# A Mamba2 block with a mixture layer: the opening of each row laid out anew, and two changes of order

## Chip, cores and metric

One Trainium2 core runs the whole program. The metric is the device time of one execution in microseconds, the median of several runs.

## What is computed

The input is x, 2 rows of 512 tokens by 512 features, in 32 bits. First x + mamba2(layernorm(x)), then y + ffn(layernorm(y)), where ffn is a base product with eight low-rank experts, two chosen for each token. The Mamba2 part, which takes nearly all the time, is:

```
gate, hBC, dt = split(h @ in_proj_w.T)           # 8192, 8192 + 2*8*128, 128 columns
hBC = silu(causal_conv4(hBC) + conv_b)           # 4 taps along the tokens
hs, B, C = split(hBC); dt = softplus(dt + dt_bias); a = A * dt
# 128 heads of 64 channels, head n uses B, C of group n % 8; chunks of 128 tokens
y_diag  = ((C @ B.T) * exp(segsum(a))) @ (hs * dt)           # inside a chunk
state_c = state_{c-1} * exp(sum a) + (B * exp(tail of a)).T @ (hs * dt)
y = y_diag + (C @ state_{c-1}) * exp(cumsum a) + D * hs
out = (rmsnorm_by_group(y * silu(gate)) * norm_weight) @ out_proj_w.T
```

## The kernel before

Each product of 32-bit operands is made as three products of rounded halves (hi x hi, hi x lo, lo x hi), twelve matmuls of 128x512 for one 512-token tile. ScalarE (ACT) rounds the weights to `whi`, GpSimd (POOL) subtracts to get `wlo`; SP's queue issues every DMA, in the order in which it is written. The order on every engine is written by hand, and semaphores (`done`, `wait_ge`) tie the engines together.

A row of 512 tokens has three stages.

**Opening.** VectorE (DVE) takes the statistics of the row, GpSimd the power -1/2, VectorE writes the normalised row `xn` (which lies in the memory of `m_t`). TensorE (PE) transposes it into the four accumulators `acc`, ScalarE copies out `xhi`, VectorE subtracts `xlo`. Then comes the product for dt (into `acc[0]`) and a chain of VectorE and ScalarE for the softplus.

**B/C groups** (`bc_steps`, j = -2 to 9; each engine has a function `bc`). In step j, TensorE projects B and C of group j into one of two pairs of banks (`bank_a`, `bank_b` or `acc[2]`, `acc[3]`); it may write a pair again when the taps (`bc_conv`) of two groups ago are done. ScalarE writes tap 3 with the bias (`bc_u0`) into `u` and `u_c` (= `y1`), one buffer each; VectorE adds the other six taps (L624); ScalarE applies silu (L433). TensorE transposes B of group h = j - 2 and forms G = B.C in step j; ScalarE copies the transposes out to `b_res` (L427), VectorE copies G out to `g_res` (L639). Between these lie the dt tables: dt and a transposed, sums along the tokens (`dt_sums`, in step 1), three exponentials and a tanh on ScalarE (`dt_tables`, in step 0), and on VectorE `fade_rows` in step 1: the quotient (1 + t)/(1 - t) of the half tanh, made of two small operations, a reciprocal (L599) and a product (L601). The quotient goes to DRAM, and each tile reads it back spread over all partitions as `fade_row`.

**Tiles** (`steps`, 64 tiles of two heads). In one step, six tiles stand at different places: `tq` (weights rounded), `tp` (hs projected into `bank_a`), `ta` (taps, gate projected into `bank_c`, decay matrix), `tx` (hs transposed into `bank_c`, then fourteen scaled copies by head, L455, to `x_dec` and `x_dt`), `tb` (state and y), `tc` (output product into `acc[0..3]`). VectorE makes the decay matrix by a scan (`fall`, L668) and multiplies it with G (`mix`, L673), twice a tile; `carry` (L651) moves the state over the chunks, from ScalarE's copy of the first one (L467). GpSimd makes `wlo` when the last product of hs has ended, then `sqacc` and the low half of the output weights (L352). TensorE's order in a step is: input to the states (L916), y inside the chunks (L927), transposes (L837), y from the states (L936), output product (L951 to L953), gate, hs. After each eighth tile `join_group` adds the four accumulators, scaled, to `xacc` (L659), and the next tile's output product waits for each.

Of the kernel before, what the change touches and what calls it, by code (L numbers as in the profile page):

```python
# [14 lines left out]
def preln_mamba2_moe_kernel(nc, x_d, wmain_d, wbc_d, wdt_d, par_d, bcpar_d, head_d, wo_d,  # L15
# [28 lines left out]
    with ExitStack() as ctx:  # L44
# [67 lines left out]
        xn = m_t[:].rearrange("p q i c l -> p (q i c l)").rearrange("p (t d) -> p t d", t=NT)  # L112
# [22 lines left out]
        u_c = y1  # L135
# [11 lines left out]
        def head_column(table, tile, c, i):  # L147
# [4 lines left out]
            "x_in0 x_in1 phase "  # L152
# [64 lines left out]
        def _(sp):  # L217
            sp.dma_start(xacc[:, 0], x_d[0].rearrange("t p d -> p t d")).then_inc(s["x_in0"], 16)
# [148 lines left out]
        def _(act):  # L367
# [4 lines left out]
            for b in range(NB):  # L372
# [11 lines left out]
                def dt_tables():  # L384
# [4 lines left out]
                    v.activation(a_tok[:], chunks(acc[0]), ACT.Copy).then_inc(s["dt_tables"], 1)  # L389
                    act.wait_ge(s["dt_sums"], b * 3 + 3)  # L390
                    v.activation(exp_acs[:], bank_d[:], ACT.Exp).then_inc(s["dt_done"], 1)
                    v.activation(decay[:], chunks(acc[1]), ACT.Exp).then_inc(s["dt_done"], 1)
                    v.activation(chunk_decay[:], chunks(bank_c), ACT.Exp).then_inc(s["dt_done"], 1)

                def bc(gp, g, h, j, half):
                    if j == 0:
                        softplus()
                    if g is not None:
                        banks = BC_BANKS[j % 2]
                        for k, dst in ((0, u), (1, u_c)):  # L400

                            act.wait_ge(s["bc_pe"], (b * NG + g) * 2 + (k + 1))
                            if j >= 1:
                                act.wait_ge(s["bc_silu"], (b * NG + g) * 2 + (k - 1))
                            hp = bcpar[:, g * 2 + k, :]
                            v.activation(dst[:], banks[k][:], ACT.Identity, scale=hp[:, TAP3:TAP3 + 1],
                                         bias=hp[:, BIAS:BIAS + 1]).then_inc(s["bc_u0"], 1)
# [6 lines left out]
                    if j == 0:  # L414
                        dt_tables()

                        v.activation(sq[:], a_t[:], ACT.Tanh, scale=0.5).then_inc(s["half_tanh"], 1)
# [10 lines left out]
                    if g is not None:  # L428
                        for k, (src, dst) in enumerate(((u, hs[:, j % 2, :]), (u_c, c_res[:, g, :]))):
                            act.wait_ge(s["bc_conv"], (b * NG + g) * 6 + (k + 5))  # L430
                            if k == 0 and j >= 2:
                                act.wait_ge(s["bc_g"], b * NG + (g - 1))
                            v.activation(dst, src[:], ACT.Silu).then_inc(s["bc_silu"], 1)  # L433
# [16 lines left out]
                def by_head(out, table, tile, n):  # L450

                    for c in range(n):
                        for i in range(2):
                            ch = slice(i * HD, (i + 1) * HD)
                            last = v.activation(out[:, c, ch], bank_c[:, c * P + i * HD:c * P + (i + 1) * HD], ACT.Copy,  # L455
# [3 lines left out]
                def step(tq, tp, ta, tx, tb, tc):  # L459
                    if ta and ta.n >= 1:  # L460
# [3 lines left out]
                    if tb:  # L464

                        done(act, "state_pe", tb.i, 2, 1)
                        v.activation(state[:, 0, :], bank_c[:, 0:P], ACT.Copy).then_inc(s["state_first"], 1)  # L467
# [58 lines left out]
        def _(dve):  # L526
# [7 lines left out]
            def layernorm(m, row):  # L534

                for t in range(NT):
                    v.bn_stats(stats[:, t, :], xacc[:, row, t, :]).then_inc(s["ln_stats"], 1)
# [16 lines left out]
            dve.wait_ge(s["x_in0"], 16)  # L554
# [3 lines left out]
            for b in range(NB):  # L558
# [19 lines left out]
                chain(v.tensor_scalar(dt_t[:], acc[0][:], head[:, 0:1], None, ALU.add), 1)  # L578
# [14 lines left out]
                def fade_rows():  # L593

                    dve.wait_ge(s["half_tanh"], b + 1)
                    v.tensor_scalar(sg[:, 0, :], sq[:], -1.0, 1.0, ALU.mult, ALU.add).then_inc(s["fade_done"], 1)
                    v.tensor_scalar(sg[:, 1, :], sq[:], 1.0, None, ALU.add).then_inc(s["fade_done"], 1)
                    dve.wait_ge(s["fade_done"], b * 4 + 1)
                    v.reciprocal(chunks(fade)[:, :, 1:P], chunks(sg[:, 0, :])[:, :, 1:P]).then_inc(s["fade_done"], 1)  # L599
                    dve.wait_ge(s["fade_done"], b * 4 + 3)  # L600
                    v.tensor_tensor(chunks(fade)[:, :, 1:P], chunks(fade)[:, :, 1:P], chunks(sg[:, 1, :])[:, :, 1:P],  # L601
                                    ALU.mult).then_inc(s["fade_done"], 1)
# [11 lines left out]
                def bc(gp, g, h, j, half):  # L614
                    if g is not None:
                        banks = BC_BANKS[j % 2]
                        for lag in range(1, 4):
                            for k, dst in ((0, u), (1, u_c)):
# [9 lines left out]
                    if j == 1:  # L628
                        fade_rows()
# [4 lines left out]
                    if j == NG + 1:  # L634
# [41 lines left out]
                def step(tq, tp, ta, tx, tb, tc):  # L676
# [56 lines left out]
                    if tc and tc.g == NG - 1:  # L733
# [3 lines left out]
                        join_group(range(NT))  # L737
# [82 lines left out]
        def _(pe):  # L820
# [21 lines left out]
            for b in range(NB):  # L842
# [3 lines left out]
                pe.wait_ge(s["ln_lo"], (b + 1) * NT)  # L846
                project(acc[0], lambda k: wdt_hi[:, k, :], lambda k: wdt_lo[:, k, :]).then_inc(s["dt_pe"], 1)
# [117 lines left out]
                def step(tq, tp, ta, tx, tb, tc):  # L965
# [10 lines left out]
                    if tx:  # L976

                        if tx.n == 0:
                            pe.wait_ge(s["bc_b_done"], b * NG + NG)
                        done(pe, "silu", tx.i)  # L980
                        done(pe, "sgate", tx.i)
# [133 lines left out]
```

## Time and profile before

| | |
|---|---|
| median of 3 runs | 1713.2 us (1710.96 to 1713.94) |
| profiled execution | 1708.61 us, span 1706.7 |
| TensorE busy | 1641.2 us (96%) |
| VectorE | 1416.8 (83%) |
| ScalarE | 1099.9 (64%) |
| GpSimd | 684.3 (40%) |
| granted clock of TensorE, mean | 0.990 of full speed |

Shares are of the span. Row 0 of the input runs from 0 to about 825 us, row 1 from there to about 1647 us, then the second layer. Times in the rows below are from the start of the span.

### The profile page before, as it was taken

How to read it: one execution, taken by the hardware profiler on the slowest of the kernel's cores; microseconds unless marked ns; L12 is line 12 of the kernel's file. 1: busy time of each engine (PE TensorE's matmuls, PEld its weight loads, DVE VectorE, ACT ScalarE, POOL GpSimd, SP SyncE). 2: the span in 40 equal slices, each digit the busy share in tenths (PEclk: the TensorE clock that was granted, in tenths of full speed). 3: DMA queues.
4: the chain of work that ended last, by engine and by line, in shares of the span. 5: the costliest groups of instructions: out<-in, count | busy, mean ns of one | idle time of the engine just before them, and what ended most of it. 6: DMA issues, size and time to landing. Idle time of an engine off the chain costs nothing.

```text
span 1706.7 us, 29053 instructions
## 1 busy us (share of the span) xinstructions
PE 1641.2 (96%) x9720; PEld 1372.7 (80%) x9720; DVE 1416.8 (83%) x2400; ACT 1099.9 (64%) x2959; POOL 684.3 (40%) x424
## 2 busy tenths in 40 slices
PE   6989999999999999999788999999999999999977
PEld 5778888888888888887677888888888888888865
DVE  5888888888898889888678888888888888888885
ACT  4666666666667666766465666667666766666640
POOL 2324444344444444443323344434443444344330
PEclk9999999999999999999899999999999999999999
DMA  3344444444545444542124545444444444444311
GB/s 125 112 134 134 142 133 128 132 142 128 131 132 142 125 133 134 142 125 80 62 74 144 131 137 138 128 129 139 136 131 126 142 135 127 130 142 134 96 55 50
DMA packets 101507, 210.91 MB, mean 124 GB/s; under 512 B 13552, under 2 KB 30576, under 8 KB 101232
## 3 DMA queue, kind: packets, MB, share of 16 engines
q1 hardware_dynamic: 101360, 209.06, 42.0%
q8 instruction: 79, 1.29, 0.3%
q14 instruction: 68, 0.56, 0.1%
HBM read 205.87 MB, written 3.15 MB: 122 GB/s over the span
## 4 chain that ended last, share of the span: by engine, by line
PE 84%; DVE 11%; ACT 2%; issue 2%; DMA 0%; POOL 0%; POOLq 0%; DVEq 0%; ACTq 0%
PE bank_a L828 19%; PE bank_c L828 18%; PE acc L951 6%; PE acc L953 6%; PE acc L952 6%; PE bank_d L927 6%; PE bank_b L936 6%; PE bank_c L837 4%; PE acc L828 3%; PE bank_b L916 3%; DVE xacc L659 2%; DVE fall L668 2%; PE bank_c L916 1%; PE bank_b L828 1%; DVE state L651 1%
## 5 line engine op out<-in xcount | busy, mean ns | idle before, releaser
L331 POOL TENSOR_TENSOR wlo<-wraw,whi 128x1024 fp32r<-128x1024 f32 x128 | 304.3, 2377 | 803.0 <-PE bank_a L828 785.4
L668 DVE TENSOR_TENSOR_SCAN fall<-fade_row,ident 128x512 f32<-128x512 f32 x256 | 311.8, 1218 | 0.1
L610 DVE SCALAR_TENSOR_TENSOR u<-bank_a,par,u 128x511 f32<-128x511 f32 (+2 forms) x384 | 285.7, 744 | 0.3
L651 DVE SCALAR_TENSOR_TENSOR state<-state,chunk_decay,bank_b 128x64 f32<-128x64 f32 x512 | 121.0, 278 | 194.5 <-ACT state L467 189.8
L455 ACT ACTIVATE x_dec<-bank_c,decay 128x64 f32<-128x64 f32 x768 | 171.1, 322 | 95.8 <-PE bank_c L837 95.8
L455 ACT ACTIVATE x_dt<-bank_c,dt_tok 128x64 f32<-128x64 f32 x1024 | 227.6, 377 | 0.0
L828 PE MATMUL bank_a<-xhi,whi 128*128 128x512 f32 x544 | 213.3, 392 | 4.3 <-DVE y L624 4.3
L828 PE MATMUL bank_c<-xhi,whi 128*128 128x512 f32 x512 | 202.7, 396 | 11.3 <-ACT x_dt L455 11.3
L951 PE MATMUL acc<-wo_split,y_split 128*128 128x512 f32 x512 | 211.1, 412 | 1.7 <-DVE y_split L725 1.7
L828 PE MATMUL bank_a<-xhi,wlo 128*128 128x512 f32 x544 | 211.8, 389 | 0.0
L828 PE MATMUL bank_a<-xlo,whi 128*128 128x512 f32 x544 | 211.7, 389 | 0.0
L447 ACT ACTIVATE u<-bank_a,par 128x512 f32<-128x512 f32 x128 | 99.9, 780 | 158.0 <-PE bank_a L828 158.0
L828 PE MATMUL bank_c<-xlo,whi 128*128 128x512 f32 x512 | 200.7, 392 | 0.0
L828 PE MATMUL bank_c<-xhi,wlo 128*128 128x512 f32 x512 | 200.7, 392 | 0.0
L953 PE MATMUL acc<-wo_split,y_split 128*128 128x512 f32 x512 | 200.6, 392 | 0.0
L952 PE MATMUL acc<-wo_split,y_split 128*128 128x512 f32 x512 | 200.0, 391 | 0.0
L673 DVE TENSOR_TENSOR m_t<-fall,g_res 128x512 f32<-128x512 f32 x256 | 186.2, 728 | 4.5
L352 POOL TENSOR_TENSOR wo_split<-woraw,wo_split 128x512 fp32r<-128x512 f32 x128 | 165.7, 1294 | 9.9 <-ACT wo_split L471 9.9
L504 ACT ACTIVATE sg<-bank_c 128x512 f32<-128x512 f32 x128 | 76.6, 598 | 131.6 <-PE bank_c L828 131.5
L345 POOL TENSOR_TENSOR sqacc<-sqacc,sq 128x512 f32<-128x512 f32 x112 | 145.0, 1295 | 32.4 <-ACT sq L500 32.4
L927 PE MATMUL bank_d<-m_t,x_dt 128*64 128x128 f32 x2048 | 140.1, 279 | 0.0
L492 ACT ACTIVATE y_split<-yg,par 128x512 fp32r<-128x512 f32 x128 | 92.7, 724 | 71.9 <-DVE yg L713 71.9
(238 smaller groups left out, 3213.1 us busy)
## 6 DMA issues: line engine op xcount, KB each, us to landing
wraw<-in_wmain_dram SPq DMA_DIRECT2D x128, 512.0 KB, 4.0
fade_row<-fade_scratch SPq DMA_DIRECT2D x256, 256.0 KB, 4.3
woraw<-in_wo_dram SPq DMA_DIRECT2D x128, 256.0 KB, 3.0
sdo<-exp_acs_scratch SPq DMA_DIRECT2D x256, 96.0 KB, 4.1
wraw<-in_wbc_dram SPq DMA_DIRECT2D x16, 512.0 KB, 3.5
xacc<-in_x_dram SPq DMA_DIRECT2D x2, 1024.0 KB, 6.4
out_dram<-xacc SPq DMA_DIRECT2D x8, 256.0 KB, 2.0
c_res<-in_wbase_dram SPq DMA_DIRECT2D x1, 1024.0 KB, 5.5
```

The source lines that it names most:

```text
L331: v.tensor_tensor(wlo[:, tp.q].rearrange("p a k c -> p (a k c)"), wraw[:, tp.q, :], whi[:, tp.q].rearrange("p a k c -> p (a k c)").bitcast ...
L345: v.tensor_tensor(sqacc[:], sqacc[:], sq[:], ALU.add).then_inc(s["sq_acc"], 1)
L352: v.tensor_tensor(wo_split[:, tb.q, 1], woraw[:, tb.q, :], wo_split[:, tb.q, 0].bitcast(F32), ALU.subtract).then_inc(s["wo_lo"], 1)
L455: last = v.activation(out[:, c, ch], bank_c[:, c * P + i * HD:c * P + (i + 1) * HD], ACT.Copy, scale=head_column(table, tile, c, i))
L610: v.scalar_tensor_tensor(out=u[:, lag:T], in0=bank_a[:, 0:T - lag], scalar=hp[:, TAP3 - lag:TAP3 - lag + 1], in1=u[:, lag:T], op0=ALU.mult ...
L668: v.tensor_tensor_scan(fall[:, i], fade_row[:, ta.q, i], ident4[:], 0.0, ALU.mult, ALU.add)\
L673: v.tensor_tensor(m_t[:, ta.q, i], chunks(fall[:, i]), g_res[:, ta.g], ALU.mult)\
L828: last = v.matmul(out, a(k), c(k), start=start and k == 0 and j == 0, stop=stop and k == KC - 1 and j == 2)
L927: last = v.matmul(bank_d[i * HD:(i + 1) * HD, c * P:(c + 1) * P], x_dt[:, c, i * HD:(i + 1) * HD], m_t[:, tb.q, i, c, :], start=True, stop ...
L951: v.matmul(acc[t][:], yhi[:, tok], wohi, start=tc.g == 0, stop=False)
L952: v.matmul(acc[t][:], yhi[:, tok], wolo, start=False, stop=False)
L953: last = v.matmul(acc[t][:], ylo[:, tok], wohi, start=False, stop=tc.g == NG - 1)
```

## The change

- Row 0 of x comes in four transfers of one token tile each, with a semaphore each; `xn` lies in `fade_row`.
- The dt product goes to `bank_c`, and its eight matmuls with `xhi` precede the four with `xlo`.
- The taps of B and C lie in `m_t`, in two pairs of buffers (`bc_u`). ScalarE's silus of group j - 1 come in step j.
- The three exponentials and the tanh move from step 0 to step 1, behind the first taps of group 1. The quotient is spread over steps 3, 4 and 5.
- The first tile's taps come one step earlier (j = 8 in place of 9), ahead of the copies of group 6.
- Tiles 0 and 1 of a row are transposed into `acc[2]` and `acc[3]`; the waits move accordingly.
- In a tile step ScalarE copies the first state before the first tap. Half of `join_group` moves to the next step, behind the carry, except for a row's last group.

```diff
-        xn = m_t[:].rearrange("p q i c l -> p (q i c l)").rearrange("p (t d) -> p t d", t=NT)
+        xn = fade_row[:].rearrange("p q i t -> p (q i) t")
-        u_c = y1
+        def bc_u(j, k):
+            return m_t[:, j % 2, k].rearrange("p c l -> p (c l)")
+        def tr_bank(tile):
+            return acc[2 + tile.n] if tile.n < 2 else bank_c
...
-            sp.dma_start(xacc[:, 0], x_d[0].rearrange("t p d -> p t d")).then_inc(s["x_in0"], 16)
+            for t in range(NT):
+                sp.dma_start(xacc[:, 0, t, :], x_d[0, t]).then_inc(s[f"x_tile{t}"], 16)
...
+                    if j == 1:
+                        dt_exps()
...
-                    if j == NG + 1:
-                        act.wait_ge(s["bc_silu"], (b * NG + NG) * 2)
+                    gs = j - 1
+                    if 0 <= gs < NG:
+                        for k, dst in enumerate((hs[:, gs % 2, :], c_res[:, gs, :])):
+                            act.wait_ge(s["bc_conv"], (b * NG + gs) * 6 + (k + 5))
+                            if k == 0 and gs >= 2:
+                                act.wait_ge(s["bc_g"], b * NG + (gs - 1))
+                            v.activation(dst, bc_u(gs, k), ACT.Silu).then_inc(s["bc_silu"], 1)
+                    if j == NG:
                         first_tap(Tile(b, 0))
                     if h is not None:
                         act.wait_ge(s["bc_tr"], b * NG + (h + 1))
                         v.activation(b_res[:, h], chunks(B_BANKS[j % 2]), ACT.Copy).then_inc(s["bc_b_done"], 1)
-                    if g is not None:
-                        for k, (src, dst) in enumerate(((u, hs[:, j % 2, :]), (u_c, c_res[:, g, :]))):
...
                 def step(tq, tp, ta, tx, tb, tc):
+                    if tb:
+                        done(act, "state_pe", tb.i, 2, 1)
+                        v.activation(state[:, 0, :], bank_c[:, 0:P], ACT.Copy).then_inc(s["state_first"], 1)
                     if ta and ta.n >= 1:
                         done(act, "silu", ta.i - 1)
                         first_tap(ta)
...
-                    if j == 1:
-                        fade_rows()
+                    fade_rows(j)
...
-                    if j == NG + 1:
+                    if j == NG:
                         for lag in range(1, 4):
                             tap(Tile(b, 0), lag)
...
+                    if tc and tc.g == 0 and tc.n:
+                        join_group(range(NT // 2, NT))
...
-                        join_group(range(NT))
+                        join_group(range(NT if tc.n == NTILE - 1 else NT // 2))
...
-                pe.wait_ge(s["ln_lo"], (b + 1) * NT)
-                project(acc[0], lambda k: wdt_hi[:, k, :], lambda k: wdt_lo[:, k, :]).then_inc(s["dt_pe"], 1)
+                pe.wait_ge(s["ln_hi"], (b + 1) * NT)
+                for i, (w, x) in enumerate(((wdt_hi, xhi), (wdt_lo, xhi), (wdt_hi, xlo))):
+                    if i == 2:
+                        pe.wait_ge(s["ln_lo"], (b + 1) * NT)
...
                         done(pe, "silu", tx.i)
-                        done(pe, "sgate", tx.i)
-                        if tb:
+                        if tx.n >= 2:
+                            done(pe, "sgate", tx.i)
                             done(pe, "state_first", tb.i)
-                        transposes(hs[:, tx.q, :], bank_c).then_inc(s["tr_pe"], 1)
+                        transposes(hs[:, tx.q, :], tr_bank(tx)).then_inc(s["tr_pe"], 1)
...
                     if ta and ta.n:
-                        done(pe, "x_dt_done", tx.i)
+                        if tx.n >= 2:
+                            done(pe, "x_dt_done", tx.i)
+                        else:
+                            done(pe, "sgate", tx.i)
```

## Rows read from the trace of the kernel before

**Rows 1.** Busy time by stretch (us): stretch, length, each engine, TensorE clock, DMA share, GB/s.

```profile
90.00:120.00 30.00, 24.36 (x138) 19.88 (x137) 25.57 (x38) 19.50 (x60) 10.36 (x5) 0.94 0.48 138
...
400.00:500.00 100.00, 99.86 (x610) 83.85 (x609) 85.98 (x148) 69.24 (x198) 44.12 (x27) 1.00 0.50 135
```

**Rows 2.** Timeline of PE: start, duration (us), operation, idle time and releaser in brackets.

```profile
44.10 0.77 PE L828 MATMUL acc<-xhi,whi 128*128 128x512 f32 x1 [2.65 <-DVE y L624]
...
96.51 0.50 PE L828 MATMUL bank_c<-xhi,whi 128*128 128x512 f32 x1 [3.35 <-ACT x_dt L455]
...
107.59 0.50 PE L828 MATMUL bank_c<-xhi,whi 128*128 128x512 f32 x1 [2.29 <-ACT x_dt L455]
...
864.17 0.47 PE L828 MATMUL acc<-xhi,whi 128*128 128x512 f32 x1 [2.65 <-DVE y L624]
...
874.08 0.47 PE L828 MATMUL bank_a<-xhi,whi 128*128 128x512 f32 x1 [2.88 <-DVE y L624]
```

**Rows 3.** Timeline of DVE in the B/C groups of row 0.

```profile
39.92 0.75 DVE L624 SCALAR_TENSOR_TENSOR u<-acc,bcpar,u 128x511 f32<-128x511 f32 x1 [8.37 <-ACT u L406]
...
44.54 3.32 DVE L599 RECIPROCAL fade<-sg 128x508 f32<-128x508 f32 x1
...
47.90 2.02 DVE L601 TENSOR_TENSOR fade<-fade,sg 128x508 f32<-128x508 f32 x1
```

**Rows 4.** Timelines of SP, DVE, PE and POOL at the start; last, landing of x.

```profile
3.57 0.43 SPq L223 DMA_DIRECT2D xacc<-in_x_dram  x1
...
11.41 1.92 DVE L561 TENSOR_SCALAR m_t<-xacc,mean,rstd 128x512 f32<-128x512 f32 x4 [0.98 <-POOL rstd L307]
...
17.16 0.50 PE L828 MATMUL acc<-xhi,wdt_hi 128*128 128x512 f32 x1 [1.41 <-DVE xlo L565]
...
17.41 4.76 POOL L321 TENSOR_TENSOR wlo<-wraw,whi 128x1024 fp32r<-128x1024 f32 x2 [6.11 <-ACT whi L412]
...
DMA to landing us min/median/max: 5.4/6.4/7.3
```

**Rows 5.** Timeline of PE: the first gate product.

```profile
85.62 0.50 PE L828 MATMUL bank_c<-xhi,whi 128*128 128x512 f32 x1
```

**Rows 6.** Timelines of DVE and POOL in the start of the main tiles.

```profile
93.85 2.65 DVE L673 TENSOR_TENSOR m_t<-fall,g_res 128x512 f32<-128x512 f32 x1
...
96.42 2.31 DVE L610 SCALAR_TENSOR_TENSOR u<-bank_a,par,u 128x511 f32<-128x511 f32 x3
...
101.76 0.69 DVE L673 TENSOR_TENSOR m_t<-fall,g_res 128x512 f32<-128x512 f32 x1
...
92.81 3.15 POOL L331 TENSOR_TENSOR wlo<-wraw,whi 128x1024 fp32r<-128x1024 f32 x1 [8.37 <-PE bank_a L828]
...
102.33 2.37 POOL L331 TENSOR_TENSOR wlo<-wraw,whi 128x1024 fp32r<-128x1024 f32 x1 [6.38 <-PE bank_a L828]
```

**Rows 7.** Timelines of PE, DVE, ACT in a join step; last, its wait, 200 to 800.

```profile
205.65 0.38 PE L916 MATMUL bank_c<-x_dec,b_res 128*128 128x128 f32 x2
...
217.21 0.38 PE L916 MATMUL bank_c<-x_dec,b_res 128*128 128x128 f32 x2
...
207.20 0.97 DVE L651 SCALAR_TENSOR_TENSOR state<-state,chunk_decay,bank_b 128x64 f32<-128x64 f32 x4
...
216.01 0.69 DVE L673 TENSOR_TENSOR m_t<-fall,g_res 128x512 f32<-128x512 f32 x1
...
206.58 0.27 ACT L467 ACTIVATE state<-bank_c 128x128 f32<-128x128 f32 x1
...
PEld bank_b L936 <- DVE state L651: 2.6, 7, 0.4
```

**Rows 8.** Timelines of PE, DVE and POOL at the end of row 0.

```profile
811.67 0.82 PE L936 MATMUL bank_b<-c_res,state 128*128 128x128 f32 x5 [1.73 <-DVE state L651]
...
809.14 1.58 DVE L673 TENSOR_TENSOR m_t<-fall,g_res 128x512 f32<-128x512 f32 x1
...
808.79 1.38 POOL L352 TENSOR_TENSOR wo_split<-woraw,wo_split 128x512 fp32r<-128x512 f32 x1 [1.37 <-ACT wo_split L471]
```

More of the change, by code:

```diff
@@ L393, in dt_tables @@
                     v.activation(chunk_decay[:], chunks(bank_c), ACT.Exp).then_inc(s["dt_done"], 1)
+                    v.activation(sq[:], a_t[:], ACT.Tanh, scale=0.5).then_inc(s["half_tanh"], 1)
                 def bc(gp, g, h, j, half):
@@ L398, in bc @@
                     if g is not None:
[L399 to L400 removed]
+                        for k in range(2):
                             act.wait_ge(s["bc_pe"], (b * NG + g) * 2 + (k + 1))
[L403 to L404 removed]
+                            if g >= 2:
+                                act.wait_ge(s["bc_silu"], (b * NG + g - 2) * 2 + (k + 1))
                             hp = bcpar[:, g * 2 + k, :]
[L406 to L407 removed]
+                            v.activation(bc_u(j, k), BC_BANKS[j % 2][k][:], ACT.Identity,
+                                         scale=hp[:, TAP3:TAP3 + 1], bias=hp[:, BIAS:BIAS + 1]).then_inc(s["bc_u0"], 1)
                     if gp is not None:
@@ L450, in by_head @@
                 def by_head(out, table, tile, n):
+                    bank = tr_bank(tile)
                     for c in range(n):
@@ L454, in by_head @@
                             ch = slice(i * HD, (i + 1) * HD)
-                            last = v.activation(out[:, c, ch], bank_c[:, c * P + i * HD:c * P + (i + 1) * HD], ACT.Copy,
+                            last = v.activation(out[:, c, ch], bank[:, c * P + i * HD:c * P + (i + 1) * HD], ACT.Copy,
                                                 scale=head_column(table, tile, c, i))
@@ L617, in bc @@
                         for lag in range(1, 4):
-                            for k, dst in ((0, u), (1, u_c)):
+                            for k in range(2):
+                                dst = bc_u(j, k)
                                 if lag == 1:
@@ L845, in _ @@
                     transposes(xn[:, t, :], acc[t]).then_inc(s["ln_tr"], 1)
-                pe.wait_ge(s["ln_lo"], (b + 1) * NT)
-                project(acc[0], lambda k: wdt_hi[:, k, :], lambda k: wdt_lo[:, k, :]).then_inc(s["dt_pe"], 1)
+                pe.wait_ge(s["ln_hi"], (b + 1) * NT)
+                for i, (w, x) in enumerate(((wdt_hi, xhi), (wdt_lo, xhi), (wdt_hi, xlo))):
+                    if i == 2:
+                        pe.wait_ge(s["ln_lo"], (b + 1) * NT)
+                    for k in range(KC):
+                        last = v.matmul(bank_c[:], w[:, k, :], x[:, k, :], start=i == 0 and k == 0,
+                                        stop=i == 2 and k == KC - 1)
+                last.then_inc(s["dt_pe"], 1)
                 def project_hs(tp):
@@ L989, in step @@
                         if tc.n == 0:
-                            pe.wait_ge(s["bc_conv"], (b * NG + NG) * 6)
+                            done(pe, "x_dt_done", tc.i + 1)
+                            pe.wait_ge(s["bc_b_done"], b * NG + NG)
                         project_out(tc)
```

40 lines of the change are left out of this document (20 added, 20 removed).

## The prediction, on record before the change was run

> **What bounds the kernel now.** I read the table by stretch first, then TensorE's own timeline for its waits, then the other engines around each wait. In the middle of a row TensorE is busy 99.86 of 100 us at full clock while VectorE has 86 and ScalarE 69 [rows 1]: nothing hidden under it counts, and only a wait of TensorE itself can be won. The waits stand at known places: twice in each row's eight B/C groups and twice in the start of the main tiles [rows 2]. There are smaller ones where a group's output is joined [rows 7] and at the row's end [rows 8]. The clock falls too: 0.94 of full speed over the 30 us with the tile start [rows 1], 30 x 0.06 = 1.8 us lost. I cost the change as waits removed, less the waits that appear in their place.
>
> **Start of a row.** Row 0 of the activations now comes in four transfers and the statistics start on the first. They could end up to 1.9 us earlier. But VectorE waits for row 1 of x before it normalises row 0. That transfer is issued at 3.57 and its landing takes 7.3, the longer of the two: 10.9 us, against a normalisation that starts at 11.41 [rows 4]. So at most 0.5 us can come of it, and three more issues of 0.44 us stand ahead of row 1's. The bounds are +0.5 and -0.9 (all 1.3 us of issue passed on, 12.2 against 11.41). The queue has more than its bandwidth takes at that time, so I take +0.3, once. The dt product starts on the rounded half while the last low half (0.7 us) is still made; the wait of 1.41 us becomes 0.7. In row 0 the next work, group 0, needs the low weights, whose first half of 4.76 us ends at 17.41 + 2.38 = 19.8 [rows 4], 0.2 us before the product ended. So there 0.2 us is won and in row 1 0.6. Sum: **1.1 us**.
>
> **B/C groups.** TensorE waits at group 3 for the taps of group 1 and at group 4 for those of group 2 [rows 2]. Taps of group 1 start late, at 39.92 after 8.37 us of idle VectorE, because ScalarE sits in group 0's tables and exponentials before it gives group 1 its first tap [rows 3]. Those of group 2 stand behind the quotient, 3.32 us of reciprocal and 2.02 us of product up to 49.92. After the change the taps have two pairs of buffers and the exponentials follow group 1's first taps. So group 1's taps run straight behind group 0's, and from the first tap to the reciprocal is 4.6 us in the trace, two small quotient operations included. With the wait for the second projection they end near 36 us, and TensorE needs them at 44.10 - 2.65 = 41.45. The first wait goes whole. The reciprocal falls to group 4, the product to group 5. A group on TensorE is 7.0 us (874.08 - 2.88 - 864.17); taps and a copy take some 4.8 of VectorE's. So 3.3 us runs over by about 1 us, and the banks are needed only two groups later, some 3 us after the taps then end. Both quotient steps are hidden. If that cover were gone the price would be the old second wait. The exponentials wait for the same sums as before; one table load now stands before them, some 0.3 us late, and group 0's transposes have 0.9 us in hand. The scratch write of the quotient is now issued some 4 groups later but ahead of the weight halves that SP waits for anyway, 6 us before the first scan needs it. In row 1 the waits are 2.65 and 2.88 us: 5.5. In row 0 the first is followed by slow matmuls, so that the same 5.6 us is lost. Sum 2 x 5.6 = **11.2 us**.
>
> **A wait that appears.** ScalarE's copy of group 6's transposes now stands behind group 7's two activations and the first tap of tile 0. Now the copy ends just before the gate product at 85.62, which shows no wait [rows 5]: there is nothing in hand. The two activations end where they do today, so one more activation of about 0.7 us is ahead of the copy: 2 x 0.7 = **-1.4 us**. It is bounded by 0 and 2 x 1.3, since VectorE's taps also start earlier by 0.6.
>
> **Start of the tiles.** Tiles 0 and 1 are transposed into accumulators, so the gate products no longer wait for the fourteen scaled copies. The two waits of 3.35 and 2.29 us go [rows 2]. What is late next? The product behind the gate needs tile 1's taps. VectorE starts them at 96.42 because its last mix (two SBUF inputs) took 2.65 us instead of 0.69: it lies behind GpSimd's 3.15 us [rows 6]. They end at 98.73; TensorE is free at 96.51 - 3.35 + 2.7 of gate product, about 95.9. That wait is 2.8 us, in the place of 3.35. Then tile 1's last mix (at 101.76) against the next low weights: 102.33 there, 0.3 us earlier now, so 102.0. The mix is first by 0.2 us and nothing is lost. One tile later it is the other way. TensorE now comes some 3 us sooner, VectorE does not. By the same durations the scan ends at 111.2 and GpSimd starts at 110.5. So the mix waits for GpSimd (held back by the scan as at 92.81, that ends about 113.4) and ends 0.5 after it, as at 96.50; the carry of the state ends at 114.7 where TensorE wants it at 112.4. That is a new wait of 2.3 us. Gain by these places: (3.35 + 2.29 + 1.7 of slow clock + 0.1) - (2.8 + 2.3) = 2.35 us a row, **4.7** for two. Its bounds: 0.5 a row with both mixes blocked, 4.6 with neither. After waits of this size the clock fell in some cases (behind 44.10 and 107.59) and not in others (behind 874.08, behind 96.51). I expect one fall a row again: **-3.0 us**, bounded by 0 and 4.
>
> The Trainium skill ("SBUF — State Buffer", section "SBUF: two separate sides") calls the shared port pair an exclusive lock, held for the whole instruction by whichever starts first. By that rule the trace's mix and GpSimd rows are one event, and pulling TensorE ahead makes such meetings likelier; without it the start of the tiles would be worth 9.2, not 4.7.
>
> **Joins.** In 14 steps (7 in each row) the state's carry at 207.20 waits for four joins of 0.66 us, and TensorE's next product waits for the carry: 2.6 us in seven waits [rows 7]. Now two joins come first. Since the state's copy also precedes the first tap on ScalarE (it began 0.93 us after the step's start at 205.65, now about 0.43), the carry starts near 206.4 and ends before TensorE asks. The other two joins are done by 208.6; the third accumulator is asked for at about 210.0. I take 0.3 for each: **4.3 us**, bounds 0 and 14 x 0.4 = 5.6. In ordinary steps the first tap is 0.35 us later, with over 3 us in hand: 0.
>
> **End of a row.** TensorE waits 1.73 us at 811.67 for the carry, which stands behind a mix of 1.58 us that began at 809.14, behind GpSimd's start of 808.79 [rows 8]. The carries 0.5 us earlier put that mix at 808.63, ahead of GpSimd by 0.16 us; then 1.4 us a row goes: **+2.8 us**, or 0 if the 0.16 is not there.
>
> **Sum.** 1.1 + 11.2 - 1.4 + 4.7 - 3.0 + 4.3 + 2.8 = 19.7 us. The profiled execution took 1708.61 (span 1706.7 and 1.9 around it), so 1688.9. The median of the runs, 1713.2, is 4.6 above that execution; in its terms 1693.5.
>
> **Rivals.** (a) The start of the tiles meets no block, or the clock stays up: 3 to 5 us more, about 1689.5. For it: the mixes and GpSimd are within a microsecond. Against: 93.85 is already blocked. (b) The 0.16 us at the row's end isn't there: 1696.3. (c) The groups keep part of their waits, for instance since the first table load or a silu is late by more than the 0.9 us in hand: half of 11.2 is lost, about 1699. (d) The waits only move: TensorE is as late at the first output product as before since VectorE sets it. Then the joins alone count: 1713.2 - 4.3 = 1709. Against it: VectorE is idle for 8.37 us in the groups. (e) Slower: in the 14 join steps the taps come 0.5 us later and GpSimd's low weights 0.3 us earlier. The last mix started at 216.01, GpSimd about 0.25 after 217.21 [rows 7]; 1.45 us in hand become 0.65. If the joins delay VectorE by more than that, the mix waits out 2.4 us, the carry ends 4.0 us into the step instead of by 2.3, and 14 x 1.7 = 24 us and the 4.3 are lost: about 1722. It decides only beyond those 0.65 us.
>
> **Chances.** Forecast 0.40, (a) 0.20, (b) 0.18, (c) 0.13, (d) 0.04, (e) 0.05. From (a) to (c) the cases span 1689.5 to 1699; with the bounds of the start (-1.2), the joins (-4.3, +1.3) and the clock I give 1686 to 1702. What a measurement of this kernel can tell from no change is 0.2%, 3.4 us. Faster by more: 0.92, within: 0.03, slower: 0.05.
>
> **What would show it.** TensorE from group 0 to the first gate product without a wait above 0.3 us and at full clock (else (c)); a wait of about 0.7 before that gate product; one near 2.8 for tile 1's taps, with a mix of some 2.6 us ahead of it; one near 2.3 for the second tile's carry. In the join steps no wait for the carry and the last mix at 0.7 us; near the row's end a mix of 0.7 ahead of GpSimd. Normalisation of row 0 still starting within 0.5 us of 11.4. I am wrong if a buffer's reader, not VectorE, is late in the groups, or if mixes in the regular steps meet GpSimd.

## The result, and the profile after

The changed kernel takes 1689.4 us (median of 4 runs, 1687.29 to 1689.84), the kernel before 1712.6 in the same comparison (4 runs). The ratio is 0.986, interval 0.985 to 0.988: 23 us less, against a forecast of 1693.5 (1686 to 1702). The profiled execution took 1689.19 us, span 1687.3, against a span of 1706.7: 19.4 us between the two traces, where the sum of terms said 19.7. That nearness is luck: several terms were off and cancelled.

The table by stretch of the changed kernel (stretch, length, engines, TensorE clock, DMA share, GB/s):

```profile
30.00:90.00 60.00, 59.34 (x316) 49.74 (x315) 45.45 (x66) 38.57 (x58) 19.30 (x9) 1.00 0.32 102
90.00:120.00 30.00, 24.60 (x132) 20.00 (x131) 27.94 (x39) 19.30 (x60) 10.96 (x5) 0.89 0.54 151
98.00:101.00 3.00, 3.00 (x14) 2.42 (x14) 1.31 (x2) 0.45 (x2) 0.74 (x1) 0.62 0.30 102
400.00:500.00 100.00, 100.00 (x616) 84.48 (x615) 86.90 (x147) 68.42 (x192) 43.49 (x27) 1.00 0.44 134
```

The B/C groups (30 to 90 us) now hold one wait of 0.66 us (60 - 59.34) and no slow clock. The start of the tiles is no better: the same 30 us have a clock of 0.89 where it was 0.94 [rows 1]. In the middle of a row TensorE went from 99.86 to 100.00 of 100, which looks like nothing and isn't.

TensorE's timeline after: the dt product, the waits of row 0, and two starts of a step with the product from the states between them.

```profile
17.24 2.07 PE L870 MATMUL bank_c<-xhi,wdt_hi 128*128 128x512 f32 x4 [0.69 <-ACT xhi L382]
...
82.45 0.50 PE L847 MATMUL bank_c<-xhi,whi 128*128 128x512 f32 x1 [0.66 <-ACT b_res L443]
...
95.68 0.50 PE L847 MATMUL bank_a<-xhi,whi 128*128 128x512 f32 x1 [2.90 <-DVE u L626]
...
113.49 1.26 PE L961 MATMUL bank_b<-c_res,state 128*128 128x128 f32 x6 [2.49 <-DVE state L667]
...
203.21 0.38 PE L941 MATMUL bank_c<-x_dec,b_res 128*128 128x128 f32 x2
...
205.49 0.83 PE L961 MATMUL bank_b<-c_res,state 128*128 128x128 f32 x6
...
214.37 0.38 PE L941 MATMUL bank_c<-x_dec,b_res 128*128 128x128 f32 x2
...
803.00 0.94 PE L961 MATMUL bank_b<-c_res,state 128*128 128x128 f32 x6 [1.61 <-DVE state L667]
```

Against [rows 2]: the four waits in the groups are gone, and the two at the start of the tiles have changed their releaser (from ScalarE's scaled copies to VectorE) more than their length, 3.35 to 2.90 and 2.29 to 2.49. The gate product's wait of 0.66 is the one that [rows 5] did not have. The join step takes 11.16 us instead of 11.56 [rows 7], with no wait for the carry. At the row's end 1.73 became 1.61 [rows 8].

Timelines after of SP's queue and VectorE at the start; last, the landing of row 1 of x:

```profile
0.80 1.81 SPq L225 DMA_DIRECT2D xacc<-in_x_dram  x4
...
4.55 0.43 SPq L230 DMA_DIRECT2D xacc<-in_x_dram  x1
...
3.54 1.35 DVE L551 BATCH_NORM_STATS2 stats<-xacc 128x6 f32<-128x512 f32 x2 [3.54 <-DMA xacc<-in_x_dram]
...
12.22 1.92 DVE L574 TENSOR_SCALAR fade_row<-xacc,mean,rstd 128x512 f32<-128x512 f32 x4 [1.42 <-DMA xacc<-in_x_dram]
...
DMA to landing us min/median/max: 7.6/7.6/7.6
```

The four issues take 1.81 us, row 1 of x is issued 0.98 later than in [rows 4], lands at 4.55 + 7.6 = 12.2, and the normalisation of row 0, which waits for it, starts 0.81 us later than before, though the statistics began at 3.54.

Timelines after of VectorE and GpSimd: taps of group 1 and 2, the start of the tiles, a join step, the end of row 0.

```profile
35.03 3.37 DVE L641 SCALAR_TENSOR_TENSOR m_t<-acc,bcpar,m_t 128x511 f32<-128x511 f32 x5 [1.45 <-ACT m_t L416]
...
42.51 0.75 DVE L641 SCALAR_TENSOR_TENSOR m_t<-bank_a,bcpar,m_t 128x511 f32<-128x511 f32 x1 [4.11 <-ACT m_t L416]
...
90.69 2.71 DVE L689 TENSOR_TENSOR m_t<-fall,g_res 128x512 f32<-128x512 f32 x1
93.33 2.30 DVE L626 SCALAR_TENSOR_TENSOR u<-bank_a,par,u 128x511 f32<-128x511 f32 x3
...
109.89 2.66 DVE L689 TENSOR_TENSOR m_t<-fall,g_res 128x512 f32<-128x512 f32 x1
112.47 0.97 DVE L667 SCALAR_TENSOR_TENSOR state<-state,chunk_decay,bank_b 128x64 f32<-128x64 f32 x4
...
204.15 0.98 DVE L667 SCALAR_TENSOR_TENSOR state<-state,chunk_decay,bank_b 128x64 f32<-128x64 f32 x4 [0.61 <-PE bank_b L941]
...
797.45 1.76 DVE L689 TENSOR_TENSOR m_t<-fall,g_res 128x512 f32<-128x512 f32 x1
...
800.38 1.67 DVE L689 TENSOR_TENSOR m_t<-fall,g_res 128x512 f32<-128x512 f32 x1
...
89.67 3.19 POOL L338 TENSOR_TENSOR wlo<-wraw,whi 128x1024 fp32r<-128x1024 f32 x1 [9.04 <-PE bank_a L847]
...
109.18 2.82 POOL L338 TENSOR_TENSOR wlo<-wraw,whi 128x1024 fp32r<-128x1024 f32 x1 [5.30 <-ACT whi L451]
...
797.11 1.55 POOL L352 TENSOR_TENSOR sqacc<-sqacc,sq 128x512 f32<-128x512 f32 x1 [4.33 <-ACT sq L512]
...
800.23 1.27 POOL L359 TENSOR_TENSOR wo_split<-woraw,wo_split 128x512 fp32r<-128x512 f32 x1 [1.57 <-ACT wo_split L483]
```

The first of group 1's six taps starts at 32.83 and the other five run from 35.03 to 38.4, where before the first stood at 39.92 [rows 3], and group 2's begin after 4.11 us of idle VectorE. Both long mixes at the start of the tiles stand where the prediction put them, each behind a GpSimd operation that began 1.0 and 0.7 us ahead. At the row's end the mix that the carry stands behind begins at 800.38, 0.15 us behind GpSimd's start of 800.23: the 0.16 us in hand weren't there. That mix cannot start before the one of 797.45 has ended, which lies behind GpSimd's `sqacc` of 797.11; before the change the same two mixes stood at 806.21 and 809.14, as far apart.

**What each stretch gave** (distance between the same two operations of TensorE in both traces, us): start to group 0, -2.2 in row 0 and +0.2 in row 1; groups up to the first gate product +5.35 and +5.29; gate product to the third tile's step -1.2 and -1.2 (40.4 before, 41.6 after); the remaining steps +6.5 and +7.1; the row's end +0.2 and +0.2; last stage -0.9. Sum 19.4. Two of these stretches differ between traces whose code is the same there: from a row's transposes to group 0 it is 7.9 to 9.4 us in the kernel before and its variants and 7.5 to 9.4 in the changed kernel and its variants, and the last stage is 70.3 to 71.7.

The steps are the surprise. Seven per row have a join and won 0.32 to 0.33 us each beyond the others; the ordinary ones, for which the prediction took 0, take 11.17 instead of 11.24 (the last of each group 12.10 instead of 12.20). Two timelines of a step without a join show where 0.07 us can hide. Before (weight loads of TensorE, TensorE, VectorE):

```profile
241.95 0.74 PEld L936 LDWEIGHTS bank_b<-c_res,state 128*128 128x128 f32 x6
...
241.96 0.93 PE L936 MATMUL bank_b<-c_res,state 128*128 128x128 f32 x6
...
240.92 0.98 DVE L651 SCALAR_TENSOR_TENSOR state<-state,chunk_decay,bank_b 128x64 f32<-128x64 f32 x4 [1.73 <-ACT state L467]
```

After:

```profile
238.89 0.75 PEld L961 LDWEIGHTS bank_b<-c_res,state 128*128 128x128 f32 x6
...
238.99 0.83 PE L961 MATMUL bank_b<-c_res,state 128*128 128x128 f32 x6
...
237.65 0.98 DVE L667 SCALAR_TENSOR_TENSOR state<-state,chunk_decay,bank_b 128x64 f32<-128x64 f32 x4 [1.60 <-PE bank_b L941]
```

Before, the carry ended at 241.90 and the first weight load of the product that reads the states came 0.05 later, together with its matmul. After, it ends at 238.63, and the load stands 0.10 us ahead of its matmul, under the matmul before. The first of the six matmuls starts 2.28 us into the step in both, but the six take 0.83 instead of 0.93. The late load sat inside "busy" time, so neither the waits nor the idle time named it.

### The profile page after: what moved, and what is told of

Read it like the earlier page. It is cut to its first block, busy times and chain, and to the rows that moved or that the text cites. A ratio compares the mean times of both kernels' runs of the same rounds, so it can differ in the third digit from the quotient of the medians.

```text
span 1687.3 us, 29052 instructions
## 1 busy us (share of the span) xinstructions
PE 1635.7 (97%) x9720; PEld 1374.6 (81%) x9720; DVE 1426.5 (85%) x2400; ACT 1091.3 (65%) x2959; POOL 689.6 (41%) x424
## 4 chain that ended last, share of the span: by engine, by line
PE 91%; DVE 6%; issue 1%; ACT 1%; DMA 0%; SPq 0%; POOL 0%; POOLq 0%; DVEq 0%
PE bank_a L847 22%; PE bank_c L847 20%; PE bank_d L952 7%; PE acc L976 7%; PE acc L978 7%; PE acc L977 7%; PE bank_b L961 5%; PE bank_c L856 4%; PE acc L847 3%; PE bank_b L941 3%; PE bank_c L941 2%; PE bank_b L847 1%; DVE fall L684 1%; PE acc L856 1%; DVE m_t L689 1%
## 5 line engine op out<-in xcount | busy, mean ns | idle before, releaser
L338 POOL TENSOR_TENSOR wlo<-wraw,whi 128x1024 fp32r<-128x1024 f32 x128 | 309.0, 2414 | 788.8 <-PE bank_a L847 760.7
L466 ACT ACTIVATE x_dt<-bank_c,dt_tok 128x64 f32<-128x64 f32 x992 | 221.6, 379 | 0.0
L466 ACT ACTIVATE x_dec<-bank_c,decay 128x64 f32<-128x64 f32 x744 | 166.3, 323 | 74.8 <-PE bank_c L856 74.8
L689 DVE TENSOR_TENSOR m_t<-fall,g_res 128x512 f32<-128x512 f32 x256 | 190.6, 744 | 4.5
L474 ACT ACTIVATE state<-bank_c 128x128 f32<-128x128 f32 x128 | 35.5, 277 | 175.2 <-PE bank_c L941 175.2
L451 ACT ACTIVATE whi<-wraw 128x1024 fp32r<-128x1024 f32 x128 | 134.7, 1052 | 0.0
```

The lines of the kernel that those rows point to most:

```text
L338: v.tensor_tensor(wlo[:, tp.q].rearrange("p a k c -> p (a k c)"), wraw[:, tp.q, :], whi[:, tp.q].rearrange("p a k c -> p (a k c)").bitcast ...
L466: last = v.activation(out[:, c, ch], bank[:, c * P + i * HD:c * P + (i + 1) * HD], ACT.Copy, scale=head_column(table, tile, c, i))
L689: v.tensor_tensor(m_t[:, ta.q, i], chunks(fall[:, i]), g_res[:, ta.g], ALU.mult)\
```

## The experiments

Medians, ratios and intervals are against the kernel before in the same job. Spans are of the profiled execution.

**The order of copy and tap, undone.** In the changed kernel ScalarE's first tap again precedes the copy of the first state:

```
-                    if tb:
-                        done(act, "state_pe", tb.i, 2, 1)
-                        v.activation(state[:, 0, :], bank_c[:, 0:P], ACT.Copy).then_inc(s["state_first"], 1)
                     if ta and ta.n >= 1:
                         done(act, "silu", ta.i - 1)
                         first_tap(ta)
                     if tb:
+                        done(act, "state_pe", tb.i, 2, 1)
+                        v.activation(state[:, 0, :], bank_c[:, 0:P], ACT.Copy).then_inc(s["state_first"], 1)
```

> The changed kernel with one edit undone: ScalarE makes the first tap before it copies the first state, as before. Theory (early copy): the ordinary tile step fell from 11.24 to 11.17 us because the state's carry on VectorE now ends before TensorE has finished its transposes, so that the first weight load of the product from the states is hidden. Then the ordinary step is 11.24 again, that weight load begins less than 0.05 us ahead of its first matmul in place of 0.10, and the kernel is 7 to 8 us slower than the changed one, about 1697. Rival (something else in the change, or a faster execution, made the step shorter): the step stays at 11.17 and the time at 1689 to 1690.

1697.0 us (ratio 0.992, 0.990 to 0.994); the span of 1695.4 is 8.1 above the changed kernel's. Every step is 11.24 again, with or without a join (the last of each group is 12.2, as before). Weight load and matmul of the product from the states start together again:

```profile
240.52 0.74 PEld L960 LDWEIGHTS bank_b<-c_res,state 128*128 128x128 f32 x6
...
240.53 0.93 PE L960 MATMUL bank_b<-c_res,state 128*128 128x128 f32 x6
```

**The same order alone, in the kernel before:**

```
+                    if tb:
+                        done(act, "state_pe", tb.i, 2, 1)
+                        v.activation(state[:, 0, :], bank_c[:, 0:P], ACT.Copy).then_inc(s["state_first"], 1)
                     if ta and ta.n >= 1:
...
-                        done(act, "state_pe", tb.i, 2, 1)
-                        v.activation(state[:, 0, :], bank_c[:, 0:P], ACT.Copy).then_inc(s["state_first"], 1)
```

> The kernel before with the one edit done alone: ScalarE copies the first state ahead of the first tap. Theory (early copy): ordinary step 11.17 in place of 11.24, joins still at their old length since the carry waits there for four joins and not for the copy; 7 to 8 us faster than before, ratio about 0.9955. Rival: step 11.24, same time as before.

1707.3 us of 1710.9 (0.997, 0.995 to 0.999); ordinary steps of 11.14 to 11.20, with the weight load 0.11 us ahead of its matmul, and join steps still 11.56. The traces differ by 7.0 us, the medians by 3.6. The granted clock goes with that gap: eight executions of this kernel at 0.986 took 1706.9 to 1709.1, three at 0.990 took 1700.2 to 1701.7, while most of the kernel before ran at 0.989 to 0.991. So the swapped lines are worth some 7 us in the steps, and in most executions a lower clock took half of it back. Why the clock was lower there, no run shows.

**Joins whole.** The changed kernel without `join_group(range(NT // 2, NT))` and with `join_group(range(NT))`.

> The changed kernel with the joins of a group's four accumulators whole again, at the end of the eighth tile's step. Theory: each of the 14 join steps grows from 11.16 to 11.5 or 11.56, 5 us in all, ratio to the changed kernel 1.003. Rival: the early copy alone already frees the carry; the join steps stay below 11.3 and the time within 2 us of the changed kernel.

1692.7 (0.990, 0.989 to 0.992), span 1691.9; the fourteen join steps are 11.57, all others 11.17. From the third tile's step to the last of a row it is 2.8 and 3.0 us longer than in the changed kernel, about 7 x 0.40. Splitting the joins is worth some 5.6 us in the steps once the copy comes first; the medians are 3.3 apart, the spans 4.6. The waits of the groups and of the tile start are the same.

**The quotient in one group.** The changed kernel with all its parts in step 1, as before; the rest stays:

```
-                    if j == 3:
+                    if j == 1:
                         dve.wait_ge(s["half_tanh"], b + 1)
...
-                    if j == 4:
+                    if j == 1:
                         dve.wait_ge(s["fade_done"], b * 4 + 1)
...
-                    if j == 5:
+                    if j == 1:
                         dve.wait_ge(s["fade_done"], b * 4 + 3)
```

> The changed kernel with the decay quotient whole again in group step 1. The prediction gave each of the old two waits to one cause: the first to ScalarE's order, the second to the quotient of some 5.4 us. Theory A (two buffers and late exponentials are enough): the taps of group 1 now end near 37 us, the quotient fills idle VectorE until about 44 and group 2's taps end near 48, before TensorE asks at 50; no wait in the groups, same time as the changed kernel within 1 us. Theory B (the spreading removes the second wait): TensorE waits 1 to 3 us at group 4 in each row, 2 to 6 us slower.

1688.4 (0.987, 0.985 to 0.989), span 1686.8: the same as the changed kernel. Its timeline of VectorE:

```profile
39.53 3.32 DVE L614 RECIPROCAL fade<-sg 128x508 f32<-128x508 f32 x1
42.89 0.69 DVE L617 TENSOR_TENSOR fade<-fade,sg 128x508 f32<-128x508 f32 x1
43.49 0.75 DVE L641 SCALAR_TENSOR_TENSOR m_t<-bank_a,bcpar,m_t 128x511 f32<-128x511 f32 x1
```

It fits in the 4.11 us of idle time ahead of group 2's taps. So with the first taps early, the quotient in one group costs nothing. In the kernel before it did stand between the taps of groups 1 and 2, from 44.54 to 49.92, but behind taps that began only at 39.92; whether spreading it alone would have removed the second wait there was not run. The product takes 0.69 us here, and 2.02 in [rows 3], where a GpSimd operation of 2.39 us had begun 0.92 ahead of it.

**GpSimd held.** In the changed kernel GpSimd waits for the last mix of the tile two back before it makes low weights:

```
                         done(pool, "hs_pe", tp.i - 1)
+                        done(pool, "mdone", tp.i - 2, 2)
                         split_weights(tp)
```

> The changed kernel, and GpSimd waits for the last mix of two tiles back before it makes a tile's low weights. Theory (meetings of mix and GpSimd make the start of the tiles late): both mixes of 2.7 us take 0.7; the wait ahead of hs of tile 2 falls from 2.90 to about 1.1 us (the low weights end later), the one for the second carry from 2.49 to 0.3; with the clock staying up for at least one of the two falls 5 to 7 us a row less, 10 to 14 in all, about 1677. Rival (VectorE is simply too full there, 27.9 of 30 us busy): the mixes are short but the waits only move to the tap or the carry behind; less than 4 us won.

1674.7 (0.979, 0.978 to 0.981), span 1672.9: 14.4 below the changed kernel's span, for one wait. TensorE, VectorE and GpSimd:

```profile
93.06 0.47 PE L848 MATMUL bank_a<-xhi,whi 128*128 128x512 f32 x1 [1.26 <-POOL wlo L338]
107.30 0.94 PE L962 MATMUL bank_b<-c_res,state 128*128 128x128 f32 x6 [0.53 <-DVE state L668]
...
89.71 0.69 DVE L690 TENSOR_TENSOR m_t<-fall,g_res 128x512 f32<-128x512 f32 x1
...
90.54 2.38 POOL L338 TENSOR_TENSOR wlo<-wraw,whi 128x1024 fp32r<-128x1024 f32 x1 [10.88 <-DVE m_t L690]
```

In the start of the tiles every mix takes 0.68 or 0.69 us and GpSimd's operation 2.38 instead of 3.19; the waits are 1.26 and 0.53 instead of 2.90 and 2.49, and the clock reads 1.00 over 90 to 120. From gate product to the third step it is 34.8 us instead of 41.6: 3.6 of waits and 3.2 of slow clock. The Trainium skill ("SBUF — State Buffer", section "SBUF: two separate sides") says that VectorE and GpSimd share a port pair which is an exclusive lock for a whole instruction; by that rule a mix behind GpSimd stretches and one ahead of it doesn't, and this pair of traces agrees (2.71 and 0.69 us).

**Accumulators or hold, one by one.** First: the changed kernel with both first tiles transposed into `bank_c` again (`tr_bank` returns `bank_c`, with its waits), without the hold.

> The changed kernel with the first two tiles transposed into bank_c again and the waits of before there. The trace of the changed kernel takes 41.6 us from the first gate product to the third tile in place of 40.4. Theory (the accumulators removed 5.64 us of waits and 5.4 came back, with two clock falls a row in place of one): waits of 3.35 and 2.3 us again in place of 2.90 and 2.49, same time within 3 us, rather faster than slower. Rival (the accumulators are worth the 2.35 us a row of the prediction and only the clock hid it): 3 to 5 us slower.

1687.5 (0.987, 0.985 to 0.989), waits 3.36 and 2.40: the two accumulators are worth nothing by themselves. From the gate product to the third step it is 41.7 us, as in the changed kernel. Second: the hold with `bank_c`.

> The changed kernel with GpSimd held behind the mixes, and with the first two tiles transposed into bank_c again. The accumulators alone were worth nothing beside the meetings of mix and GpSimd. Theory (the two parts need each other): the waits of 3.36 and 2.40 us for the scaled copies are there whatever GpSimd does, so the time is that of the kernel with bank_c alone, 1686 to 1688, 11 to 13 us slower than with the hold and the accumulators (1674.7). Rival (holding GpSimd is worth its 14 us by itself): 1675 to 1680.

1688.9 (0.986, 0.983 to 0.989). Its TensorE and VectorE:

```profile
92.55 0.79 PE L848 MATMUL bank_c<-xhi,whi 128*128 128x512 f32 x1 [3.36 <-ACT x_dt L467]
105.17 0.50 PE L848 MATMUL bank_c<-xhi,whi 128*128 128x512 f32 x1 [2.40 <-ACT x_dt L467]
...
89.87 0.69 DVE L690 TENSOR_TENSOR m_t<-fall,g_res 128x512 f32<-128x512 f32 x1
```

The mixes are short and TensorE waits as long as ever. Third: the hold alone in the kernel before.

> The kernel before with GpSimd held behind the mixes. Theory (before the change TensorE waits there for the scaled copies, which do not depend on the mix): the mix of 2.65 us takes 0.7, and the waits of 3.35 and 2.29 to 2.4 us stay; same time within 1 us. Rival: the start of the tiles was late for the meeting already, 3 us faster or more.

1712.0 of 1713.0 (0.9995, 0.998 to 1.001); the mixes take 0.69 us, and waits of 3.36 and 2.31 us stay. So there are two causes of nearly the same price, one behind the other: removing either alone gives nothing beyond what a measurement can tell, removing both 14 us in the changed kernel.

**The gate product's wait, and row 1 of x.** The changed kernel with ScalarE's copy of group 6 ahead of the first tap, and with VectorE's wait for row 1 of x behind the normalisation of row 0:

```
-                    if j == NG:
-                        first_tap(Tile(b, 0))
                     if h is not None:
                         act.wait_ge(s["bc_tr"], b * NG + (h + 1))
                         v.activation(b_res[:, h], chunks(B_BANKS[j % 2]), ACT.Copy).then_inc(s["bc_b_done"], 1)
+                    if j == NG:
+                        first_tap(Tile(b, 0))
...
-            dve.wait_ge(s["x_in1"], 16)
             for b in range(NB):
...
                                     ALU.subtract, ALU.mult).then_inc(s["ln_xn"], 1)
+                if b == 0:
+                    dve.wait_ge(s["x_in1"], 16)
```

> The changed kernel with two small edits in separate places. ScalarE copies group 6's transposes ahead of tile 0's first tap: theory, the wait of 0.66 us ahead of the first gate product goes in both rows (-1.3 us); rival, the taps of tile 0 are late and the wait moves to hs of tile 1. VectorE waits for row 1 of x behind row 0's normalisation in place of ahead of it: theory, normalisation starts near 10.8 us, when the weights of dt are split, in place of 12.2 (-1.4 us); rival, the weights' transfer is as late and nothing is won. Sum by theory 2.7 us faster than the changed kernel.

1682.1 (0.983, 0.982 to 0.985), span 1680.0: 7.3 less. The gate product's wait is gone in both rows (1.3) and the transposes of row 0 start at 11.96 instead of 12.91 (0.95). Of the rest, 3.2 us lie in row 1's start of the tiles, whose two waits are unchanged. The table by stretch of the changed kernel around them:

```profile
904.00:924.00 20.00, 16.76 (x101) 14.03 (x102) 18.08 (x28) 14.09 (x42) 8.11 (x4) 0.89 0.59 164
923.00:927.00 4.00, 4.00 (x15) 3.28 (x14) 3.97 (x8) 0.89 (x3) 0.00 (x0) 0.59 0.84 261
```

and of this one, for the same operations:

```profile
902.00:922.00 20.00, 17.48 (x114) 14.66 (x115) 19.64 (x31) 14.71 (x43) 8.55 (x4) 1.00 0.61 192
919.00:923.00 4.00, 4.00 (x20) 3.31 (x19) 3.97 (x7) 1.12 (x2) 0.00 (x0) 1.00 0.81 251
```

Waits of 2.90 and 2.49 us stand in both, and after them the clock read 0.59 in the one (0.50, the lower level of 1.2 GHz, from 923 to 926) and 1.00 in the other. Of the remaining 1.9 us, 1.4 are in the last stage and 0.5 between row 0's transposes and group 0, the two stretches that differ between traces of the same code. So of the expected 2.7 the two edits themselves gave 2.3, 3.2 is clock, and 1.9 is within those differences.

**Row 0 of x in one transfer.** The changed kernel with one `dma_start` of the whole row in place of four.

> The changed kernel with row 0 of x in one transfer again. Theory (row 1 of x sets the start, and three more issues ahead of it make it late): normalisation starts at 11.3 to 11.5 us in place of 12.2 to 12.8; 0.8 to 1.4 us faster. Rival (bandwidth sets row 1's landing): 12.2 as before, same time. The clock in the first dt product may differ between executions by up to 2 us and is read apart.

1687.4 (0.985, 0.983 to 0.987), 2.0 below the changed kernel; span 1685.2. Its VectorE and TensorE:

```profile
11.46 1.91 DVE L573 TENSOR_SCALAR fade_row<-xacc,mean,rstd 128x512 f32<-128x512 f32 x4 [0.98 <-POOL rstd L313]
...
16.49 1.21 PE L869 MATMUL bank_c<-xhi,wdt_hi 128*128 128x512 f32 x4 [0.69 <-ACT xhi L381]
```

The normalisation starts 0.76 us sooner than with four transfers. Here the first four matmuls of the dt product took 1.21 us, against 2.07 in the changed kernel's trace; kernels with four transfers showed both values, so that difference isn't the transfers'. So 0.8 of the 2.0 us is the transfer, and the rest lies with that product. The Trainium skill ("Perfetto Trace Analysis", section "DMA Optimizations") says that splitting DMAs may let some start sooner and, where the DMA engines are generally idle, may let the task end sooner. Here the statistics did start sooner (3.54 us, against 6.32 in this run); the end came later, since a second transfer queued behind the pieces set it.

**All remedies.** The hold, the two edits above, and a second hold at the row's end:

```
+                    if tb and not tp and tb.n + 1 < NTILE:
+                        done(pool, "mdone", tb.i + 1, 2)
                     if tc:
                         done(pool, "y_sq", tc.i)
```

> The changed kernel with all of it: GpSimd held behind the mixes in the start and at the end of a row, group 6's copy first, row 1 of x awaited later. At the row's end the mixes of 1.76 and 1.67 us take 0.7 each and the wait of 1.61 us for the carry goes (-3.2 us for two rows). Theory: the sum of the parts, 10 to 14 + 2.7 + 3.2, about 1671. Rival: the clock falls or VectorE's own load give half of it back, about 1680.

**1666.6 us** (0.974, 0.973 to 0.976), span 1665.5: 22.8 below the changed kernel, 43.6 below the one before. Its TensorE and VectorE at the row's end:

```profile
797.73 0.94 PE L965 MATMUL bank_b<-c_res,state 128*128 128x128 f32 x6 [0.26 <-DVE state L671]
...
790.26 0.69 DVE L693 TENSOR_TENSOR m_t<-fall,g_res 128x512 f32<-128x512 f32 x1
```

The wait of 1.61 is 0.26, and the stretch up to the next row's transposes is 1.7 us shorter (21.5 against 23.2). The time is 4 us below the expected 1671: by spans, the hold gave 13.7 us, the two small edits 2.2 and the row ends 3.7, and the other 2.3 of 21.8 lie in the two stretches that differ between traces of the same code.

## Why the prediction came out where it did, step by step

- **Start of a row: +1.1 forecast, -2.0 measured.** The failed step is "the queue has more than its bandwidth takes at that time, so I take +0.3". What happened lies at my other bound: the three more issues passed on 0.98 us, the landing took 7.6 instead of 7.3, and the normalisation came 0.81 late. The slow dt product took 1.4 more (from the transposes to group 0, 9.3 us against 7.9 in the trace before, whose product ran at full speed in that row), which no term had and which is a difference between executions. Row 1: 0.2 instead of 0.6. Its product was slow in both traces; it started 0.72 sooner and took 4.88 us instead of 4.34. At full speed the low weights would have capped the gain there as in row 0: in two other traces of changed kernels group 0 of row 1 waits 0.43 and 0.47 us for them.
- **B/C groups: +11.2 less 1.4 forecast, +10.6 measured.** Both waits went, and the gate wait of 0.66 a row appeared, exactly through the copy behind the first tap. One price was wrong: "If that cover were gone the price would be the old second wait". With the quotient in one group again no wait came back: the early first taps and the second pair of buffers had removed both. What the groups gave beyond the waits (0.4 a row in row 1) I can't place.
- **Start of the tiles: +4.7 less 3.0 forecast, -2.4 measured.** The mechanism held in detail: 2.8 and 2.3 forecast, 2.90 and 2.49 measured, each behind a stretched mix. The mis-sized term is "I expect one fall a row again": there were two, at some 1.6 us each (3.2 us for two, from the held kernel), and my bound of 4 us for all falls was too low as well. The second fall does not hang on the accumulators. The kernel before and its two variants took 40.3 to 40.5 us from gate product to third step in all six rows, while with `bank_c` and the waits of before the changed kernel took 41.7. Of its sixteen rows without both remedies, fifteen took 41.6 to 41.9 and one 38.4. Why the same waits cost one fall there and mostly two here stays open. The 9.2 us that I set beside the skill's rule also left the first meeting in: with no meeting at all the stretch takes 34.8 us instead of 40.4, 11.3 for two rows.
- **Joins: +4.3 forecast, +4.6 measured.** Here I credited two edits where one did it. Split joins without the early copy give 11.24 in every step; the early copy without split joins leaves 11.56.
- **Ordinary steps: 0 forecast, +9.0 measured** (118 x 0.07 = 8.3, and two steps of the kernel before that were 0.27 longer). The failed step is the rule with which I began, "only a wait of TensorE itself can be won". The 99.86 in [rows 1] could not show it: nine steps of 0.07 are 0.6 us in 100, and only 0.14 were idle. A delayed matmul counts as busy. That the order of copy and first tap makes the 0.07 is shown by both swaps; that the weight load is how it does so is read from the rows, which agree in both swaps.
- **Row end: +2.8 forecast, +0.4 measured.** Rival (b): the 0.16 us wasn't there. The failed step is "The carries 0.5 us earlier put that mix at 808.63". The mix came 0.20 us earlier in its step, not 0.5, since the mix ahead of it, which ends 0.55 us after GpSimd's `sqacc` in both traces, sets its start. The carry ends 0.1 us earlier in the step.
- **The level.** I added 4.6 us because the runs' median stood that far above the profiled execution. For the kernel before it stood 4.0 above in the comparison above (1712.6 against 1708.6), for the changed one 0.2 (1689.4 against 1689.2). The clock of the kernel before differed between executions: those at 0.986 to 0.987 took 1715 to 1717 us, those at 0.990 mostly 1707 to 1710. The changed kernel's was 0.988 in all four. So 19.4 us between traces became 23 between medians.

Errors of -3.1 (start), +0.8, -4.1, +0.3, +9.0, -2.4 and -0.9 (last stage, not forecast, and no more than it differs between traces of the same code) leave -0.3 (rounded terms). The range held; its middle rested on luck with the signs. Rival (e), the mixes of the join steps running into GpSimd, did not come: the last mix at 214.28 started 0.33 us ahead of GpSimd's 214.61, less than the 0.65 I had given it.

## What to carry to other kernels

Ask of each wait that you remove what is late next, and then take that away in the same step: here two causes with nearly equal prices hid each other, and either remedy alone was worth nothing, together 14 us, nearly half of it clock. Where two engines stretch each other's operations, the order of starts counts more than the durations, and one semaphore that holds the one with slack can be the cheapest edit of all. Compare the length of a repeated step over the whole trace, to 0.01 us, not only its idle time: 0.07 us in each of 118 steps (8.3) was more than the two waits of the groups in a row (5.5), which the profile names.

## What the runs showed of the hardware that was not expected

- Where the operand of a weight load arrived only when its matmul could start, a step took 11.24 us instead of 11.17, all of it inside busy time (weight load 0.01 us ahead of the matmul before, 0.10 after). The order that does it is shown; the weight load as its way is read from the rows.
- Equal waits do not cost equal clock. After 2.90 and 2.49 us the granted clock read 0.59 in one execution and 1.00 in another, 3.2 us for the pair of waits. The first dt product took 1.2 or 2.1 us for its first four matmuls in kernels with the same code there; the clock read 1.00 over 16 to 23 us in both, so only the durations show it.
- A mix behind GpSimd took 2.65 to 2.71 us, and the GpSimd operation that it met 2.82 to 3.19 instead of 2.38: both were longer, and with the hold neither was (0.69 and 2.38).
